# Gates spread over partitions as two one-row transfers per expert tile, issued from SyncE's queue with the experts' weights

## What was changed

Both kinds of load leave GpSimd's queue for SyncE's. The gates of a tile become two transfers, each of one row onto 64 partitions, and VectorE's wait counts both. In a step `up`, SyncE asks first for the gates of tile m+3, once VectorE has read the result of step m-1, and then for the weights of tile m+4, once the values of m have their lower part. GpSimd keeps the `lower` instructions. `EPT` is 2, `H` is 64, `HALF` is 512.

```diff
@@ block.sync @@
+                def load_expert(m):
+                    sp.dma_start(expert_sb[:, m % RING, :], experts[m % ET]).then_inc(expert_in[m % RING], 16)
+
+                def load_gates(m):
+                    hf, j = divmod(m, ET)
+                    for n in range(EPT):
+                        row = w_dram[EPT * j + n:EPT * j + n + 1, half(hf)]
+                        sp.dma_start(gate_bc[H * n:H * n + H, m % RING, :],
+                                     bass.AP(row.tensor, row.offset, [[0, H], [1, HALF]])
+                                     ).then_inc(gate_in[m % RING], 16)
...
+                    if s[0] == "logits":
+                        hold(acc_read, "acc", 0)
+                        for m in range(RING):
+                            load_expert(m)
+                    if s[0] == "up":
+                        m = s[1] * ET + s[2]
+                        if 1 <= m and m - 1 + RING < NH * ET:
+                            read(("up",) + divmod(m - 1, ET))
+                            load_gates(m - 1 + RING)
+                        if m + RING < NH * ET:
+                            hold(vals_down, "up", m + 1)
+                            load_expert(m + RING)
...
+                        hold(gates_out, "turn", sec.no["turn"][s], 16 * TT)
+                        for m in range(RING):
+                            load_gates(m)
@@ block.gpsimd @@
-                def load_expert(m):
-                    pool.dma_start(expert_sb[:, m % RING, :], experts[m % ET]).then_inc(expert_in[m % RING], 16)
-
-                def load_gates(m):
-                    hf, j = divmod(m, ET)
-                    row = w_dram[EPT * j:EPT * j + EPT, half(hf)]
-                    pool.dma_start(gate_bc[:, m % RING, :],
-                                   bass.AP(row.tensor, row.offset, [[T, EPT], [0, H], [1, HALF]])
-                                   ).then_inc(gate_in[m % RING], 16)
...
-                        if m + RING < NH * ET:
-                            hold(vals_down, "up", m + 1)
-                            load_expert(m + RING)
-                        if 1 <= m and m - 1 + RING < NH * ET:
-                            b, n = sec.bank(("up",) + divmod(m - 1, ET))
-                            hold(bank_read[b], b, n)
-                            load_gates(m - 1 + RING)
@@ block.vector, step up @@
-                        dve.wait_ge(gate_in[r], (sec.value("turn", 0) * (NH * ET // RING) + m // RING + 1) * 16)
+                        dve.wait_ge(gate_in[r], (sec.value("turn", 0) * (NH * ET // RING) + m // RING + 1) * 16 * EPT)
```

More of the change, by code:

```diff
@@ L325, in bass_hybrid_kernel @@
         passed = sem("passed")
-        passed_too = sem("passed_too")
         consts = sem("consts")
@@ L479, in emit @@
             def emit(sec, it):
-                def hold(semaphore, kind, n, each=1):
-                    pool.wait_ge(semaphore, sec.value(kind, n, each))
-                    pool.sem_inc(passed_too, 1)
-                def load_expert(m):
-                    pool.dma_start(expert_sb[:, m % RING, :], experts[m % ET]).then_inc(expert_in[m % RING], 16)
-                def load_gates(m):
-                    hf, j = divmod(m, ET)
-                    row = w_dram[EPT * j:EPT * j + EPT, half(hf)]
-                    pool.dma_start(gate_bc[:, m % RING, :],
-                                   bass.AP(row.tensor, row.offset, [[T, EPT], [0, H], [1, HALF]])
-                                   ).then_inc(gate_in[m % RING], 16)
                 def lower(m, upper_parts, parts, c, lowered):
@@ L501, in emit @@
                 for s in sec.steps:
[L502 to L506, removed]
                     if s[0] == "inputs":
@@ L513, in emit @@
                             lower(m, keys_up, keys_parts, 0, keys_down)
-                        hold(gates_out, "turn", sec.no["turn"][s], 16 * TT)
-                        for m in range(RING):
-                            load_gates(m)
                     if s[0] == "up":
```

## What the kernel has to compute

```python
sel = jax.nn.sigmoid(xt @ expert_sel.T)              # xt: (8192, 256), expert_sel: (32, 256)
sel_val, sel_idx = jax.lax.top_k(sel, 2)
w = jnp.zeros((T, E)).at[jnp.arange(T)[:, None], sel_idx].add(sel_val)
h = jax.nn.relu(jnp.einsum('td,edh->teh', xt, keys))   # keys: (32, 256, 64)
out = jnp.einsum('teh,te,ehv->tv', h, w, values)       # values: (32, 64, 256)
```

## Where the time went without the edit

| what | value |
|---|---|
| median of three runs | 4135.63 us |
| profiled execution: time, span | 4131.6 us, 4129.9 us |
| busy, share of the span | PE 84%, DVE 49%, ACT 40%, POOL 19% |
| mean granted TensorE clock | 0.88 |
| chain that ended last | PE 51%, DVE 14%, DMA 12%, issue 10%, ACT 7% |
| in it, gates from DRAM | 9% |
| in it, experts' weights from DRAM | 3% |

### One profiled run, no edit

One profiled execution on the slowest core, in us unless ns is written; L12 is line 12 of the kernel. 1 busy time (PEld: TensorE's weight loads), 2 busy tenths in 40 slices (PEclk: granted clock), 3 DMA queues, 4 the chain that ended last, 5 costly groups with the idle time before them and its releaser, 6 DMA issues.

```text
span 4129.9 us, 54399 instructions
## 1 busy us (share of the span) xinstructions
PE 3465.9 (84%) x18386; PEld 1874.5 (45%) x18386; DVE 2018.6 (49%) x2825; ACT 1666.6 (40%) x2604; POOL 767.5 (19%) x1051
## 2 busy tenths in 40 slices
PE   5898789887898878988789888898789987898866
PEld 2344554435534455344554445443454434544444
DVE  6435572355724566245652556434563345733533
ACT  1453335442363423634236342453334543355322
POOL 0000260003500044000530005300152001610035
PEclk7797899988998889979899788997889978999889
DMA  3011440214402143022420224211341113411134
GB/s 92 1 42 31 105 119 15 57 25 110 114 12 52 40 115 97 16 57 51 111 77 16 57 66 112 61 31 42 78 111 49 42 31 90 118 32 41 31 89 117
DMA packets 229742, 263.78 MB, mean 64 GB/s; under 512 B 137424, under 2 KB 139472, under 8 KB 229328
## 3 DMA queue, kind: packets, MB, share of 16 engines
q1 hardware_dynamic: 73808, 124.88, 12.6%
q0 software_dynamic: 155648, 135.17, 12.6%
HBM read 145.80 MB, written 9.44 MB: 38 GB/s over the span
## 4 chain that ended last, share of the span: by engine, by line
PE 51%; DVE 14%; DMA 12%; issue 10%; ACT 7%; SPq 2%; POOL 2%; DVEq 0%; ACTq 0%; POOLq 0%
PE ps_acc L588 9%; DMA probs<-gates_dram 9%; PE ps_two L693 8%; PE ps_acc L597 8%; DVE tops L1055 7%; PE ps_one L540 4%; PE ps_one L542 3%; PE ps_one L541 3%; PE ps_two L657 3%; PE ps_one L693 3%; DMA expert_sb<-experts_dram 3%; POOL nat L498 2%; SPq L424 2%; ACT probs L862 1%; ACT stacks L845 1%
## 5 line engine op out<-in xcount | busy, mean ns | idle before, releaser
L1055 DVE TENSOR_REDUCE tops<-ps_two 128x2 bf16<-128x1024 f32 (+3 forms) x896 | 963.0, 1110 | 414.6 <-PE ps_two L657 245.2
L862 ACT ACTIVATE probs<-ps_two 128x1024 f32<-128x1024 f32 (+1 forms) x704 | 642.7, 961 | 302.3 <-PE ps_two L693 229.1
L657 PE MATMUL ps_two<-stacks 32*128 32x512 f32 (+3 forms) x1792 | 444.1, 522 | 254.2 <-DVE tops L1055 200.1
L486 POOL DMA_DIRECT2D expert_sb<-experts_dram x256 | 142.8, 560 | 2593.6 <-DVE rsum L1069 2459.5
L693 PE MATMUL ps_two<-stacks 97*128 97x512 f32 (+3 forms) x1408 | 469.4, 445 | 61.9 <-ACT probs L862 33.5
L588 PE MATMUL ps_acc<-probs,v_sb 128*32 128x512 f32 (+3 forms) x3584 | 475.4, 605 | 0.0
L597 PE MATMUL ps_acc<-probs,ones 128*32 128x512 f32 (+3 forms) x3584 | 448.5, 574 | 0.0
L806 ACT CAST nat<-expert_sb 128x256 fp32r<-128x256 f32 x256 | 103.1, 405 | 850.2 <-DVE probs L1151 604.7
L498 POOL TENSOR_TENSOR nat<-expert_sb,nat 128x256 fp32r<-128x256 f32 x512 | 376.9, 740 | 371.3 <-ACT nat L806 279.6
L657 PEld LDWEIGHTS ps_two<-stacks 32*128 32x128 f32 x1792 | 178.2, 208 | 546.4 <-DVE tops L1055 307.2
L693 PEld LDWEIGHTS ps_two<-stacks 97*128 97x128 f32 x1408 | 253.8, 199 | 335.4 <-issue 189.6
(11 more groups left out here) (129 smaller groups left out, 4754.5 us busy)
## 6 DMA issues: line engine op xcount, KB each, us to landing
stacks<-nat SPq DMA_DIRECT2D x792, 128.0 KB, 2.4
expert_sb<-experts_dram POOLq DMA_DIRECT2D x256, 256.0 KB, 5.5
probs<-gates_dram POOLq DMA_DIRECT2D x256, 256.0 KB, 8.7
x_in<-x_in_dram SPq DMA_DIRECT2D x9, 1024.0 KB, 4.9
out_dram<-x_res SPq DMA_DIRECT2D x16, 512.0 KB, 4.2
probs<-mats_dram SPq DMA_DIRECT2D x1, 2048.0 KB, 9.4
gates_dram<-w_turn SPq DMA_DIRECT2D x64, 16.0 KB, 1.6
sel_w<-sel_dram SPq DMA_DIRECT2D x1, 32.0 KB, 8.5
```

What stands on the lines that cost most here:

```text
L657: mm = pe.matmul(acc[:, HALF * e:HALF * e + n_keys], q_st[rows, g, j, P * i:P * i + P], k_st[rows, g, j, HALF * kh:HALF * kh + n_keys], st ...
L862: done(act.activation(probs[:, n % 2, per * i:per * i + per, a:HALF], acc[:, :, a:HALF], ACT.Exp, scale=SCALE), s + (i,))
L1055: done(dve.reduce_max(tops[:, kh, 2 * pr:2 * pr + 2, i], acc[:, :, 0:cols(st, i, kh)], AX_X), s)
```

## Measured

Run time went down by 5.8%.

The kernel after takes 3896.84 us (median of four runs, 3895.28 to 3906.99); the kernel before took 4133.61 us beside it (4131.19 to 4144.11). The ratio is 0.9425, 95% interval 0.9406 to 0.9444: 5.75% faster, 237 us. The profiled execution has a span of 3895.7 us.

The account below looks back on a forecast made before the run. The gates' transfers were taken to bind the expert steps; some 36 us from the last image and 190 us from seven interleaved ones made 226 us, less a little for the clock, giving 3920 us, range 3845 to 4010 us.

Parts of the forecast that it names:

- What bound the kernel: Expert steps: the gates' transfers, not an engine, bind; last image 4.2 us a step, 130.2 us for 31 steps.
- the loop of the weights: Expert steps after the change: two steps hold copies, lower part, issue and 3 us landing, about 6 us; 3.0 to 3.3 us a step.
- Why the landing would fall: Gates' transfers: 128 KB each on SyncE's queue, where that size lands in 2.4 us against 8.7 us.
- The earlier moment: Expert steps: gates of tile m+3 no longer queue behind GpSimd's work of step m, leaving about one step earlier.
- GpSimd relieved of 1.4 us a step: Expert steps: GpSimd loses 1.4 us of issuing per step.
- The sum: Whole kernel: last image some 36 us, seven interleaved images at 27 us each give 190 us, together 226 us.
- the first gates: Start of an image's expert steps: the wait for its first gates shortens, 5 us saved in the last image.
- The deduction for the clock: Whole kernel: a little taken off the 226 us for matmuls running closer together at a lower granted clock.
- The other side: Loads: 64 same-row reads and one SyncE queue make landings 10 us or more, 4200 us; slower by over 0.3%: 0.03.

## Review

### Why the prediction was right, and which of its reasons was not

The outcome's main cause is the shape of the gates' transfers. The old transfer, one pattern that begins with two rows and repeats each on 64 partitions, keeps two DMA engines busy; the two one-row transfers run on all sixteen. With this split alone, both kinds of load left on GpSimd's queue and at their old moment, the kernel took 3961.26 us, ratio 0.9571, and the gates landed in 3.1 us instead of 8.7. That is 4.29 of the 5.75%. The queue by itself would have done harm: with everything moved to SyncE's queue but the transfer left whole, it took 4507.11 us, ratio 1.0881.

**The time.** 3920 us was predicted, in 3845 to 4010 us; measured were 3896.84 us. That it came out is in part luck: the prediction counted on the queue and on the smaller size, and the change happened to contain, as the way to the smaller size, the split that did the work. With the move of the queue and the earlier moment, but without the split, the time was 4507.11 us.

**What bound the kernel: right.** The prediction said that the gates' transfers, 8.7 us from issue to landing and asked for three steps ahead, set the pace of the expert steps of the last image, 4.2 us each. In the kernel after their landing is 3.0 us and the step 2.85 us. What it undervalued is the loop of the weights, which was nearly as long. The weights landed in 5.5 us only because the gates' transfers ran beside them. With the gates alone moved and split, the weights, untouched on GpSimd's queue, landed in 3.0 us. With the gates asked for a step earlier and nothing else changed, the kernel took 4116.14 us, 0.46% less, and the last image's 31 steps took 131.7 us instead of 130.2: the gates' loop then had four steps' time instead of three, but ScalarE waited 83.3 us for weights there instead of 36.8, and their loop bound at 4.2 us. The prediction had the weights land in 3 us because of SyncE's queue; with the weights moved there and the gates left as they were, they landed in 5.1 us.

**Why the landing would fall: wrong.** This step of the prediction failed. The prediction put the fall from 8.7 us to some 2.4 us down to SyncE's queue and to transfers of 128 KB. Neither is the reason. On GpSimd's queue two one-row transfers landed in 3.1 us. The size is not it either: the weights' transfers of 256 KB land in 2.7 to 3.1 us wherever the gates are split. On SyncE's queue the two-row transfers ran at 48 to 55 GB/s, the second of them landed 12.3 us after its issue, and the weights behind it landed in 9.5 us instead of 2.8. Running alone, one of them used 13.1% of the sixteen DMA engines, two engines' worth, with exactly two packets under way for 89% of the time. The step of 5.97 us (185.2 us for 31) in that run is about what these rates give: 262 KB of gates at some 52 GB/s are 5.0 us, and two sixteenths of the 262 KB of weights on the same two engines 0.6 us. The Trainium skill, DMA: Bandwidth & Descriptors, "Why a DMA increments its semaphore by 16 and not by 1", has the rule: a transfer is spread over the largest number up to 16 that divides the slowest dimensions of both patterns, here 2 for the old one and 16 for 64 partitions. It agrees with the packets of 4 bytes that close a transfer's shares on SyncE's queue, 2 for the unsplit transfer and 16 for each of the split ones. The old transfer on GpSimd's queue had 528 packets, the two new ones there 96 together.

Why the same shape was dearer on SyncE's queue is seen in the packets too. There the first old transfers of the last image ran one after the other, two packets at a time, and gave results 5.3 us apart. On GpSimd's queue up to 8 packets were under way, seldom 9, while four of them ran, and the results came 2.5 us apart. The 4-byte packets there come in bunches of 14, 12, 10 and 8, and the other 20 of the 64 over the next microseconds; four images of the eight were looked at, and all four show it. Each transfer thus found two more engines taken than the one before it, which fits four transfers on eight different engines and not four on the same two. The Trainium skill, DMA: Bandwidth & Descriptors, the same section, says that GpSimd's queue moves round the engines from transfer to transfer while SyncE's keeps to the lowest ones. The bunches agree with the first half; which engines SyncE's queue used no trace here names.

**The earlier moment: right in sign, not needed.** It was counted as a second cut of the loop. With the gates asked for behind the weights again, the rest as in the change, the kernel took 3903.09 us, ratio 0.9441 (0.9410 to 0.9472) against 0.9425 (0.9406 to 0.9444): no difference that these runs show. By itself, on the old queue and unsplit, it brought 0.46%.

**GpSimd relieved of 1.4 us a step: right, and priced by nothing in the sum.** With the split alone on GpSimd's queue the last image's step was 3.66 us, and its chain mostly GpSimd's issues and lower parts; with the gates moved as well, and earlier, it was 3.2 us; with the weights too, 2.85 us. Over the whole kernel the ratio goes from 0.9571 to 0.9462 (0.9434 to 0.9490) and to 0.9425 (0.9406 to 0.9444), some 60 us, once the transfers are split. The last of these steps is not clear of the intervals.

**The sum.** Expected in the last image were 31 us from the steps and 5 us from the first gates; the steps gave 41.9 us, the first gates about 5. The remaining loop of the weights was estimated at 3.0 to 3.3 us a step. With the weights left on GpSimd's queue, landing in 3.0 us, it does bind, at 3.2 us. With the whole change TensorE binds in its place, at 2.72 us for twelve matmuls in most steps (the prediction had 2.6), since the weights land in 2.8 us and are mostly in time. In an image whose steps are interleaved with the next image's row maxima, 27 us were expected with the first gates; 21.8 us came from the steps (152.8 us over seven) and some 5 us from the first gates. The 27 us do not follow from the prediction's own terms: 0.8 us in each of 31 steps and 5 us for the first gates are 30 us. By the steps alone it had 0.8 us, and measured were 0.7. The total of 226 us met 237 us.

**The deduction for the clock: wrong.** The prediction took a little off, some 10 us between its sum and 3920 us, for matmuls that run closer together at a lower granted clock. The granted clock rose instead, from 0.92 to 0.99 in an interleaved stretch and from 0.94 to 0.96 in the last image.

**The other side.** It was said that 64 reads of one row and a single queue might make each landing 10 us or more. They do not: the split transfers read one row 64 times each and share the queue with the weights at 3.0 us. Landings of that size did come on that queue, with the transfer left whole.

### What to carry to other kernels

When a transfer lands much later than one of equal size beside it, as here 8.7 us against 5.5 us, look first at how its pattern begins, then at its queue: a leading dimension of 2 kept 256 KB on two DMA engines, and what was behind it on them waited. Splitting that dimension into transfers of its own brought 4.3% on the old queue, while moving the unsplit transfer to another queue, together with the weights, cost 8.8%. And ask what a slow transfer does to its neighbours: the weights' 5.5 us were a price of the gates.

### What was not expected

- An unchanged transfer became nearly twice as fast. The weights land in 5.5 us beside the old gates' transfers, 3.0 us without them, and 5.1 us when the two kinds are on different queues. Separate queues did not separate them.
- On GpSimd's queue a two-row transfer of 256 KB made 528 packets, two one-row transfers of the same bytes 96; the 528 are 64 of 4096 bytes, 16 of 4 and 448 of 8, and the 8-byte ones went with the split. 448 is 14 times 32, which fits fillers for the fourteen engines that carry no data; that the first transfer's closing packets come 14 together, and 2 late, agrees, but what the 8-byte packets are for no trace shows. On this queue the page's count of packets under 512 bytes gives such a transfer away: 137424 before, 26832 after. On SyncE's it does not: the kernel with the unsplit transfer there has 19152, fewer than with the split ones.
- SyncE's own issuing is held up when a transfer sits on two DMA engines. An issue of the unsplit transfer took 0.50 us in the median and 7.16 us at most; of the split ones in the kernel after, 0.59 us and 2.36 us.
- The granted clock stood higher where TensorE waited less: 0.81 in the last image of the kernel with the unsplit transfer on SyncE's queue, 0.94 before, 0.96 after. After the wait for the first gates the first eleven matmuls of the last image take 0.43 us and more each, at the lower of the clock's two levels, 1.2 GHz, and the next ones 0.23 us, at 2.4 GHz.
